# A layer-normed block on eight cores: the own tokens only centred, their 1/std moved onto later products, and the last quarter of a weight fold put behind the transposes

## The chip, the cores and the metric

The kernel runs on one Trainium2 chip, as one program on all 8 cores, each with its own 512 of the 4096 tokens. The time is that of the slowest core, in device microseconds (us). A core has TensorE (PE in the profile) for matrix products, VectorE (DVE), ScalarE (ACT), GpSimd (POOL) and SyncE, which here only issues DMAs. The engines run their own instruction streams and meet at semaphores.

## The reference

Each token (a row of 512 numbers) is layer-normed, goes through attention and through a gated feed-forward, and the product of the two is added to it:

```
xn  = (x - mean) / sqrt(var + 1e-5)
q, k = xn @ Wq.T, xn @ Wk.T                  # rank 64, the same scores for all 16 heads
attn = softmax(q @ k.T)                      # 2048 x 2048 per batch, 2 batches
s   = (attn @ (xn @ Wv.T)) @ Wo.T
g   = silu( (silu(xn @ w_gate.T) * (xn @ w_up.T)) @ w_down.T )   # hidden size 2048
out = x + s * g
```

As all heads share one attention matrix, `Wv` and `Wo` are folded into one 512 x 512 matrix ("the fold").

## The kernel before

**Tiling.** A core holds the 2048 tokens of its batch as 16 tiles of 128 (its own 512 tokens are tiles 0 to 3). Products are done in float32r with each operand split into a rounded part (`hi`, a copy by ScalarE) and the rest (`lo`, a subtraction by VectorE), and three matmuls (hi·hi, hi·lo, lo·hi) in the place of one. So nearly every operand costs ScalarE one copy and VectorE one subtraction. `copy` (L568) is ScalarE's helper and `rest` (L707) VectorE's; the rows of the trace under these lines are told apart by their tiles.

**The start.** `Wv` and `Wo` arrive in four quarters of the inner dimension, `fold_whole[:, 0..3]`. Quarters 0 to 2 are split and multiplied in parts (L368, L380). The own x tiles are loaded ahead of the fourth quarter, which arrives in three pieces and is multiplied unsplit, as f32 (`fold_whole_part`, L354, into PSUM banks 0 to 3). On VectorE the own tiles get their statistics (L728, L876); ScalarE takes the square root (L656), VectorE the reciprocal and one correction step (L747 to L750), and then writes each tile normalised in place (L756). TensorE does three of the four f32 products, the 16 transposes of the normalised tiles (`turn`, L387), and the fourth f32 product. ScalarE and VectorE copy the transposes out as `xt_own` hi and lo, and the gate product of hidden block 0 starts as they come (`first_gate`, L442).

**The stages.** The hidden dimension is worked in 16 blocks, `c` = 0 to 15. TensorE does `gate(c)`, `up(c)` and `down(c-1)`, 12 matmuls into one or four banks each. ScalarE applies SiLU to the gate bank (L672), VectorE multiplies it by the up bank (L918), and the product is split for `down(c)`. The next block's weights are loaded, and split on both engines, meanwhile. `gate(c+1)` waits until the gate bank has been read, `up(c+1)` until the up bank has been.

**Work beside the stages.** A table, `BESIDE`, written by `put(...)`, says at which place of which stage (GATE, UP, DOWN, REST) everything else is done, on each engine in its stream: statistics of the other 12 tiles, splitting the transposed x of the other tokens, the query and key products, the 16 score tiles with their running maximum, the maximum over all scores (`find_max`), the shift by it, the normalising of the other 12 tiles (L756 again), and the first exponentials. The 1/std of the other tokens comes from three Newton steps on GpSimd (L332 to L335), and it scales the scores' rows (L617).

**The end.** Attention over 16 key tiles (L521, 192 matmuls), with the last `down` among them, then the product with the fold, the gating, the residual and the store.

## Time and profile before

| | us |
|---|---|
| median of 3 runs | 227.76 (227.7 to 228.62) |
| the profiled execution, its own time | 228.1 |
| span of its slowest core (2) | 226.6 |
| spans of the others | 225.2 to 226.1 |
| TensorE busy on core 2 | 220.1 (97% of the span) |
| VectorE, ScalarE, GpSimd busy | 159.4, 113.9, 4.3 |

The span runs from a core's first instruction to its last; the profiled execution's time is 1.5 us above the longest span. Busy times of different engines overlap. A row of a timeline has its start, its length, engine, line, operation, what is written and read, how many instructions are merged in it, and in brackets how long the engine was idle before, and what released it. One f32 product of 128 x 512 stands as two records. Matmuls are pipelined and the length of one reaches into the next, so that starts, and not lengths, tell their pace.

### The profile page before, as it was taken

The numbers are of one execution on the slowest core, as the hardware profiler recorded it, in microseconds if no ns is written. First come the engines' busy times: TensorE is split into PE (matmuls) and PEld (weight loads), VectorE is DVE, ScalarE is ACT, GpSimd is POOL, SyncE is SP. The second block draws the span as 40 slices with busy tenths as digits, with TensorE's granted clock in tenths as the row PEclk, the third lists the DMA queues.
The fourth block names the chain that finished last, engine by engine and source line by source line (L and its number), as shares of the span: only waits on it lengthen the run. The fifth ranks groups of instructions, "written<-read, shape, count | busy, mean of one in ns | idle before, by whom it ended". The sixth has DMA issues, their size and how long they took to land.

```text
span 226.6 us, 3437 instructions; the slowest of 8 cores (225.2 to 226.6 us)
## 1 busy us (share of the span) xinstructions
PE 220.1 (97%) x986; PEld 181.9 (80%) x986; DVE 159.4 (70%) x297; ACT 113.9 (50%) x199; POOL 4.3 (2%) x20
## 2 busy tenths in 40 slices
PE   7699999999999999999999999999999999999994
PEld 7576888888888888888888888888888888888883
DVE  2485997986995957588986674988620899962255
ACT  4205887554664556563344288474316999302200
POOL 1000000000005000000000000000000000000000
PEclk9969999999999999999999999999999999999999
DMA  6999987795214030504404412422103900000013
GB/s 145 257 311 306 344 234 307 197 250 204 77 64 137 5 139 1 142 0 140 136 15 130 139 33 108 142 85 57 46 0 97 276 0 1 0 3 0 0 46 139
DMA packets 10193, 26.69 MB, mean 118 GB/s; under 512 B 960, under 2 KB 1984, under 8 KB 9536
## 3 DMA queue, kind: packets, MB, share of 16 engines
q1 hardware_dynamic: 9744, 25.17, 35.7%
q10 hardware_dynamic: 432, 1.31, 1.8%
q8 instruction: 8, 0.13, 0.2%
q14 instruction: 9, 0.07, 0.1%
HBM read 24.38 MB, written 2.10 MB: 117 GB/s over the span
## 4 chain that ended last, share of the span: by engine, by line
PE 94%; DMA 3%; DVE 0%; SPq 0%; ACT 0%; issue 0%; DVEq 0%; ACTq 0%
PE ps L347 43%; PE ps L475 19%; PE ps L521 19%; PE ps L380 3%; PE ps L426 3%; DMA fold_whole<-wvo 3%; PE ps L407 2%; PE ps L354 2%; PE ps L442 1%; PE ps L387 1%; SPq L276 0%; ACT fold_hi L568 0%; DVE g L945 0%; DVE x_res L948 0%; PE ps L395 0%
## 5 line engine op out<-in xcount | busy, mean ns | idle before, releaser
L475 PE MATMUL ps<-xt_own,gu_hi 128*128 128x512 f32 x128 | 39.5, 390 | 0.0
L347 PE MATMUL ps<-xt_own,gu_hi 128*128 128x512 f32 x120 | 36.9, 389 | 0.0
L707 DVE TENSOR_TENSOR gu_lo<-gu_whole,gu_hi 128x512 fp32r<-128x512 f32 x32 | 21.9, 687 | 13.1 <-ACT gu_hi L568 13.1
L475 PEld LDWEIGHTS ps<-xt_own,gu_hi 128*128 128x128 f32 x128 | 23.9, 188 | 5.0 <-issue 0.2
L568 ACT ACTIVATE gu_hi<-gu_whole 128x512 fp32r<-128x512 f32 x32 | 19.1, 624 | 14.9 <-DMA gu_whole<-wgu 14.9
L347 PEld LDWEIGHTS ps<-xt_own,gu_hi 128*128 128x128 f32 x120 | 22.5, 188 | 4.7
L475 PE MATMUL ps<-xt_own,gu_lo 128*128 128x512 f32 x64 | 24.9, 389 | 0.0
L347 PE MATMUL ps<-down_hi,gated_hi 128*128 128x512 f32 x64 | 24.9, 389 | 0.0
L347 PE MATMUL ps<-down_lo,gated_hi 128*128 128x512 f32 x64 | 24.9, 389 | 0.0
L347 PE MATMUL ps<-down_hi,gated_lo 128*128 128x512 f32 x64 | 24.9, 389 | 0.0
L521 PE MATMUL ps<-p_hi,xn_hi 128*128 128x512 f32 x64 | 24.9, 389 | 0.0
L521 PE MATMUL ps<-p_lo,xn_hi 128*128 128x512 f32 x64 | 24.9, 389 | 0.0
L521 PE MATMUL ps<-p_hi,xn_lo 128*128 128x512 f32 x64 | 24.9, 389 | 0.0
L347 PE MATMUL ps<-xt_own,gu_lo 128*128 128x512 f32 x60 | 23.4, 389 | 0.0
L568 ACT ACTIVATE gated_hi<-gated_whole 128x512 fp32r<-128x512 f32 x16 | 10.1, 631 | 17.2 <-DVE gated_whole L918 15.5
L860 DVE TENSOR_TENSOR p_sum<-p_sum,p_whole 128x512 f32<-128x512 f32 x15 | 10.3, 685 | 9.9 <-ACT p_whole L622 9.9
L672 ACT ACTIVATE silu<-ps 128x512 f32<-128x512 f32 x16 | 9.6, 598 | 10.1 <-PE ps L347 9.9
L475 PEld LDWEIGHTS ps<-xt_own,gu_lo 128*128 128x128 f32 x64 | 12.0, 188 | 2.5
L347 PEld LDWEIGHTS ps<-down_lo,gated_hi 128*128 128x128 f32 x64 | 12.0, 188 | 2.5
L521 PEld LDWEIGHTS ps<-p_lo,xn_hi 128*128 128x128 f32 x64 | 12.0, 188 | 2.5
L347 PEld LDWEIGHTS ps<-down_hi,gated_lo 128*128 128x128 f32 x64 | 12.0, 188 | 2.5
L521 PEld LDWEIGHTS ps<-p_hi,xn_lo 128*128 128x128 f32 x64 | 12.0, 188 | 2.5
(127 smaller groups left out, 375.4 us busy)
## 6 DMA issues: line engine op xcount, KB each, us to landing
gu_whole<-wgu SPq DMA_DIRECT2D x16, 512.0 KB, 4.9
down_whole<-wdown SPq DMA_DIRECT2D x16, 256.0 KB, 3.3
xn_whole<-x SPq DMA_DIRECT2D x3, 1024.0 KB, 11.2
xr_whole<-xt SPq DMA_DIRECT2D x2, 1024.0 KB, 17.4
fold_whole<-wvo SPq DMA_DIRECT2D x2, 512.0 KB, 7.5
xn_whole<-x SPq DMA_DIRECT2D x4, 256.0 KB, 9.2
fold_scratch<-fold_out SPq DMA_DIRECT2D x1, 1024.0 KB, 6.2
xr_whole<-xt ACTq DMA_DIRECT2D x1, 1024.0 KB, 8.1
```

The costliest lines, as they stand in the source:

```text
L347: ins = mm(dst, stat(a), mov(b), start=(first and i == 0), stop=(last and i == 2))
L354: mm(ps[:, k, :], fold_whole[:, KD - 1, WV, k * P:(k + 1) * P], fold_whole[:, KD - 1, WO, :], start=False, stop=True).then_inc(fold_done, 1)
L380: mm(ps[:, k, :], fold[a][:, j, WV, k * P:(k + 1) * P], fold[b][:, j, WO, :], start=False, stop=False)
L387: one = nc.tensor.transpose(ps[:, TURN_BANKS[k], t * P:(t + 1) * P], xn_whole[:, t, k * P:(k + 1) * P], ident[:])
L407: last = mm(ps[:, B_SIDE, :], wkk[:, k, :], (xr_hi, xr_lo)[b][n % 2][:, k, :], start=(k == 0 and b == HI), stop=(k == KD - 1 and b == LO))
L426: last = mm(ps[:, B_SIDE + j % 2, :], keys[:, j * P:(j + 1) * P], qs[:, h, :], start=(h == HI), stop=(h == LO))
L475: last = mm(ps[:, B_UP, :], (gu_hi, gu_lo)[a][c % 2][:, 1, k, :], xt_own[:, b, k, :], start=(k == 0 and i == 0), stop=(k == KD - 1 and i = ...
L521: last = mm(ps[:, B_AX + k, :], xn[a][:, j, k * P:(k + 1) * P], p[b][:, j, :], start=(j == 0 and i == 0), stop=(j == TILES - 1 and i == 2))
L568: return nc.scalar.activation(dst, src, ACT.Copy)
L672: nc.scalar.activation(silu[:, c % 2, :], ps[:, GATE_BANK[c], :], ACT.Silu).then_inc(silu_done, 1)
L707: return nc.vector.tensor_tensor(dst, whole, first.bitcast(F32), ALU.subtract)
L860: nc.vector.tensor_tensor(p_sum[:], p_sum[:], p_whole[:, j, :], ALU.add).then_inc(summed, 1)
```

## The change

The own x tiles are no longer normalised, only centred: the mean is subtracted, by GpSimd for tiles 0 to 2 (`CENTRED_BY_POOL = 3`) and by VectorE for tile 3. What stands in `xt_own` is thus not divided by std, and 1/std of the own tokens comes in later: as a row over tokens (`rstd_row`) onto the gate product (`scale_gate`, VectorE, for every c), onto the query product (`make_own`), as ScalarE's scale on the last SiLU, on the scores and on the split of p; the other 12 tiles are centred in the split for attention and never normalised in place. The up product stays without it, and the last SiLU's scale makes up for that. GpSimd makes the own 1/std (`own_deviation`) and lays it out (`lay_out_rstd`), VectorE spreads it to a row (`spread_rstd`). TensorE does the 16 transposes right behind the third quarter's parts, and then all four f32 products in a row (`fold_last`). The fourth quarter is loaded in one piece, the first gate and up weights in two. The first up product goes to bank 1. The places in `BESIDE` are moved.

```diff
+CENTRED_BY_POOL = 3
+HIGH_FIRST = (9, 11, 12, 13, 14,)
+LOW_FIRST = (9, 11, 13, 14,)
-put("stats", range(TT, TILES), (0, GATE), (0, DOWN), (2, UP), (2, DOWN), (3, DOWN), (4, GATE))
+put("stats", range(TT, TILES), (0, DOWN), (1, REST), (2, UP), (3, UP), (4, GATE), (5, UP))
...
-put("norm", range(TT, TILES), (4, DOWN), (6, DOWN), (7, UP), (8, UP), (8, DOWN), (9, DOWN), (10, DOWN), (12, UP),
-    (13, DOWN), (14, UP), (14, DOWN), (15, GATE))
...
@@ gpsimd
+            def centre(t):
+                pool.wait_ge(aggr_ready, t + 1)
+                nc.gpsimd.tensor_tensor(xn_whole[:, t, :], xn_whole[:, t, :], mv[:, t, 0:1].broadcast_to([P, DIM]),
+                                        ALU.subtract).then_inc(centred_pool, 1)
...
+            for t in range(CENTRED_BY_POOL):
+                centre(t)
+            pool.wait_ge(aggr_ready, TT)
+            own_deviation()
+            lay_out_rstd()
             other_deviations(1)
@@ tensor
             def turn(t):
 
-                pe.wait_ge(xn_ready, t + 1)
+                if t < CENTRED_BY_POOL:
+                    pe.wait_ge(centred_pool, t + 1)
+                else:
+                    pe.wait_ge(centred_dve, t - CENTRED_BY_POOL + 1)
...
             def gate(c):
                 pe.wait_ge(gu_lo_ready, 2 * c + 1)
-                wait(pe, silu_done, c)
+                if GATE_BANK[c - 1] == B_GATE:
+                    pe.wait_ge(gate_scaled, c)
...
-            for k in range(KD - 1):
-                fold_whole_part(k)
             for t in range(TT):
                 turn(t)
-            fold_whole_part(KD - 1)
+            fold_last()
             first_gate()
@@ scalar
             for c in range(HC):
+                if c in HIGH_FIRST:
+                    split_gu(c + 1, GATE)
                 beside(stages, (c, GATE))
-                act.wait_ge(gate_done, c + 1)
-                wait(act, mul_done, c - 1)
-                nc.scalar.activation(silu[:, c % 2, :], ps[:, GATE_BANK[c], :], ACT.Silu).then_inc(silu_done, 1)
+                act.wait_ge(gate_scaled, c + 1)
+                nc.scalar.activation(silu[:, c % 2, :], silu[:, c % 2, :], ACT.Silu).then_inc(silu_done, 1)
@@ vector
+            def scale_gate(c):
+
+                dve.wait_ge(gate_done, c + 1)
+                dve.wait_ge(rstd_row_ready, 1)
+                wait(dve, mul_done, c - 1)
+                nc.vector.tensor_tensor(silu[:, c % 2, :], ps[:, GATE_BANK[c], :], rstd_row[:], ALU.mult
+                                        ).then_inc(gate_scaled, 1)
...
-            statistics(0)
-            for t in range(1, TT):
+            for t in range(TT):
                 statistics(t)
-                aggregate(t - 1)
-            aggregate(TT - 1)
-            own_deviation()
-            for t in range(TT):
-                normalize(t)
+                aggregate(t)
+                if t >= CENTRED_BY_POOL:
+                    centre(t)
+            guess_own()
+            for k in range(KD - 1):
+                turn(k)
             split_gu(0, GATE)
-            for k in range(KD):
-                turn(k)
+            turn(KD - 1)
             split_gu(0, UP)
```

TensorE's stream at the start, before: the parts of the fold's third quarter, then the f32 products and the transposes.

```order
L380 MATMUL ps<-fold_lo,fold_hi 128x512 x4
L354 MATMUL ps<-fold_whole 128x512 x3
L387 MATMUL ps<-ident,xn_whole 128x128 x16
L354 MATMUL ps<-fold_whole 128x512
L442 MATMUL ps<-xt_own,gu0_hi 128x512
```

The same place after the change.

```order
L413 MATMUL ps<-fold_lo,fold_hi 128x512 x4
L429 MATMUL ps<-ident,xn_whole 128x128 x16
L419 MATMUL ps<-fold_whole 128x512 x4
L484 MATMUL ps<-xt_own,gu0_hi 128x512
```

Three f32 products have moved from ahead of the transposes to behind them; the number of matmuls is the same.

VectorE's stream between the last rest of the fold and the first transposes that it copies out, before.

```order
L728 BN_STATS stats<-xn_whole 128x6 x2
L876 BN_AGGR mv<-stats 128x2
L728 BN_STATS stats<-xn_whole 128x6
L876 BN_AGGR mv<-stats 128x2
L728 BN_STATS stats<-xn_whole 128x6
L876 BN_AGGR mv<-stats 128x2 x2
L747 RECIPROCAL rstd<-std 128x4
L748 SCALAR_TENSOR_TENSOR newton<-rstd 128x4
L749 SCALAR_TENSOR_TENSOR newton<-mv,newton 128x4
L750 SCALAR_TENSOR_TENSOR rstd<-newton,rstd 128x4
L756 TENSOR_SCALAR xn_whole<-xn_whole,mv,rstd 128x512 x4
L707 TENSOR_TENSOR gu0_lo<-gu0_whole,gu0_hi 128x512
```

The same place after the change.

```order
L785 BN_STATS stats<-xn_whole 128x6
L953 BN_AGGR mv<-stats 128x2
L785 BN_STATS stats<-xn_whole 128x6
L953 BN_AGGR mv<-stats 128x2
L785 BN_STATS stats<-xn_whole 128x6
L953 BN_AGGR mv<-stats 128x2
L785 BN_STATS stats<-xn_whole 128x6
L953 BN_AGGR mv<-stats 128x2
L803 TENSOR_SCALAR xn_whole<-xn_whole,mv 128x512
L808 RECIPROCAL rstd<-std 128x4
L764 TENSOR_TENSOR xt_own<-ps,xt_own 128x512 x3
```

Each mean follows its own statistics at once, three of the four writes of a tile and the three correction steps are gone from VectorE. GpSimd's stream there after the change (before, it had nothing between the identity matrix and its Newton steps):

```order
L324 AFFINE_SELECT ident<-ident 128x128
L337 TENSOR_TENSOR xn_whole<-xn_whole,mv 128x512 x3
L343 TENSOR_SCALAR var<-mv 128x4
L345 TENSOR_TENSOR newton<-rstd 128x4
L346 TENSOR_TENSOR newton<-newton,var 128x4
L347 TENSOR_SCALAR newton<-newton 128x4
L348 TENSOR_TENSOR rstd<-rstd,newton 128x4
L355 COPY own_cols<-rstd 32x4 x4
L358 COPY own_cols<-own_cols 32x16 x3
```

VectorE's stream after the change from the end of stage 8 into stage 9, with the maximum over all scores.

```order
L764 TENSOR_TENSOR gated0_lo<-gated0_whole,gated0_hi 128x512
L889 STREAM_TRANSPOSE turned<-run_max 128x512
L892 TENSOR_REDUCE quarter<-turned 128x16
L895 COPY quarters<-quarter 32x16 x4
L897 TENSOR_REDUCE whole_row<-quarters 32x16
L904 COPY whole_row<-whole_row 32x16 x3
L906 STREAM_TRANSPOSE max_row<-whole_row 128x512
L764 TENSOR_TENSOR gu0_lo<-gu0_whole,gu0_hi 128x512
L820 TENSOR_TENSOR silu<-ps,rstd_row 128x512
L921 TENSOR_TENSOR p_whole<-p_whole,max_row 128x512 x2
L997 TENSOR_TENSOR gated1_whole<-ps,silu 128x512
```

L820 is the new scaling of the gate product; before, `find_max` stood one stage earlier and no instruction of VectorE stood between the gate product and its SiLU.

## Rows read from the trace of the kernel before

**Rows 1.** The page: busy times of the slowest core.
```profile
PE 220.1 (97%) x986; PEld 181.9 (80%) x986; DVE 159.4 (70%) x297; ACT 113.9 (50%) x199; POOL 4.3 (2%) x20
```

**Rows 2.** Spans and mean granted TensorE clock of cores.
```profile
core 2: 226.6 us, clock 0.992
...
core 7: 226.1 us, clock 1.000
```

**Rows 3.** Core 2, who waited for whom on PE: us in total, times, longest.
```profile
PE ps L380 <- ACT fold_hi L568: 1.9, 1, 1.9
```

**Rows 4.** Core 7, timeline of PE at the start.
```profile
9.94 1.17 PE L380 MATMUL ps<-fold_hi 128*128 128x512 f32 x4 [1.89 <-ACT fold_hi L568]
...
14.57 1.07 PE L380 MATMUL ps<-fold_lo,fold_hi 128*128 128x512 f32 x4
16.49 2.81 PE L354 MATMUL ps<-fold_whole 128*128 128x512 f32 x6 [0.85 <-DMA fold_whole<-wvo]
19.14 1.91 PE L387 MATMUL ps<-ident,xn_whole 128*128 128x128 f32 x16
20.88 1.02 PE L354 MATMUL ps<-fold_whole 128*128 128x512 f32 x2
21.56 0.58 PE L442 MATMUL ps<-xt_own,gu_hi 128*128 128x512 f32 x1
24.50 0.63 PE L475 MATMUL ps<-xt_own,gu_hi 128*128 128x512 f32 x2
```

**Rows 5.** Core 7, timeline of DVE, the own tiles.
```profile
12.76 1.28 DVE L728 BATCH_NORM_STATS2 stats<-xn_whole 128x6 f32<-128x512 f32 x2
13.95 0.16 DVE L876 BATCH_NORM_AGGREGATE mv<-stats 128x2 f32<-128x6 f32 x1
...
15.27 0.37 DVE L876 BATCH_NORM_AGGREGATE mv<-stats 128x2 f32<-128x6 f32 x2
16.13 0.18 DVE L747 RECIPROCAL rstd<-std 128x4 f32<-128x4 f32 x1 [0.49 <-ACT std L656]
16.42 0.16 DVE L748 SCALAR_TENSOR_TENSOR newton<-rstd 128x4 f32<-128x4 f32 x1
...
17.23 1.92 DVE L756 TENSOR_SCALAR xn_whole<-xn_whole,mv,rstd 128x512 f32<-128x512 f32 x4
```

**Rows 6.** Core 2, timeline of PE at the start.
```profile
17.09 2.73 PE L354 MATMUL ps<-fold_whole 128*128 128x512 f32 x6
...
25.06 0.63 PE L475 MATMUL ps<-xt_own,gu_hi 128*128 128x512 f32 x2
```

**Rows 7.** Core 2, a window: busy of PE, PEld, DVE, ACT, POOL; PEclk, DMA, GB/s.
```profile
10.00:15.00 5.00, 5.00 (x15) 3.96 (x16) 4.90 (x11) 0.63 (x1) 0.00 (x0) 0.66 0.99 297
```

**Rows 8.** Core 7, windows, the same columns.
```profile
10.00:15.00 5.00, 5.00 (x22) 4.14 (x23) 4.77 (x11) 0.64 (x1) 0.00 (x0) 1.00 0.97 305
...
25.00:60.00 35.00, 35.00 (x156) 28.84 (x155) 30.04 (x50) 23.40 (x43) 0.00 (x0) 1.00 0.74 223
...
170.00:214.00 44.00, 44.00 (x196) 36.44 (x195) 27.99 (x52) 25.11 (x45) 0.00 (x0) 1.00 0.16 49
```

**Rows 9.** Core 2, timeline of POOL.
```profile
1.23 0.20 POOL L314 MEMSET ident<- 128x128 f32 x1
1.64 0.29 POOL L316 TENSOR_SCALAR_AFFINE_SELECT ident<-ident 128x128 f32<-128x128 f32 x1 [0.20 <-POOL ident L314]
67.60 0.63 POOL L332 TENSOR_TENSOR newton<-rstd 128x12 f32<-128x12 f32 x1 [65.67 <-DVE rstd L739]
68.37 0.21 POOL L333 TENSOR_TENSOR newton<-newton,var 128x12 f32<-128x12 f32 x1
```

**Rows 10.** Core 7, timeline of DVE, around the maximum over the scores.
```profile
101.01 0.69 DVE L707 TENSOR_TENSOR gated_lo<-gated_whole,gated_hi 128x512 fp32r<-128x512 f32 x1
101.61 0.71 DVE L818 STREAM_TRANSPOSE turned<-run_max 128x512 f32<-128x512 f32 x1
...
106.08 0.65 DVE L707 TENSOR_TENSOR xn_lo<-xn_whole,xn_hi 128x512 fp32r<-128x512 f32 x1
```

More of the change, by code:

```diff
@@ L87 @@
 XN_BESIDE = 8
-put("split_xn", range(XN_BESIDE), *[(c, GATE) for c in range(8, HC)])
+put("split_xn", range(XN_BESIDE), (7, GATE), (8, GATE), (9, REST), (10, GATE), (10, DOWN), (11, GATE), (12, REST), (14, DOWN))
 def build_program():
@@ L201, in build_program @@
         x_loaded = [sem(f"x_loaded{t}") for t in range(TT + BLOCKS - 1)]
-        wv_last_loaded = [sem(f"wv_last_loaded{i}") for i in range(2)]
+        gu_first_loaded = [sem(f"gu_first_loaded{i}") for i in range(2)]
         wqk_loaded = sem("wqk_loaded")
@@ L280, in _ @@
                 sp.dma_start(xn_whole[:, t, :], x[t]).then_inc(x_loaded[t], 16)
-            sp.dma_start(fold_whole[:, KD - 1, WO], wvo[KD - 1, :, WO]).then_inc(wvo_loaded[KD - 1], 16)
-            for i, half in enumerate(HALVES):
-                sp.dma_start(fold_whole[:, KD - 1, WV, half], wvo[KD - 1, :, WV, half]).then_inc(wv_last_loaded[i], 16)
-            load_gu(0)
+            load_wvo(KD - 1)
+            for part in (GATE, UP):
+                sp.dma_start(gu_whole[0][:, part], wgu[0, :, part]).then_inc(gu_first_loaded[part], 16)
             sp.dma_start(wqk_whole[:], wqk).then_inc(wqk_loaded, 16)
@@ L381, in fold_part, with fold_last @@
                        start=False, stop=False)
+            def fold_last():
+                pe.wait_ge(wvo_loaded[KD - 1], 16)
+                for k in range(KD):
+                    mm(ps[:, k, :], fold_whole[:, KD - 1, WV, k * P:(k + 1) * P], fold_whole[:, KD - 1, WO, :],
+                       start=False, stop=True).then_inc(fold_done, 1)
             def turn(t):
-                pe.wait_ge(xn_ready, t + 1)
+                if t < CENTRED_BY_POOL:
+                    pe.wait_ge(centred_pool, t + 1)
+                else:
+                    pe.wait_ge(centred_dve, t - CENTRED_BY_POOL + 1)
                 for k in range(KD):
@@ L467, in up @@
             def up(c):
-                wait(pe, mul_done, c)
+                if c == 0:
+                    pe.wait_ge(fold_copied, 2)
+                elif UP_BANK[c - 1] == B_UP:
+                    pe.wait_ge(mul_done, c)
                 for k in range(KD):
@@ L570, in split_gu @@
             def split_gu(c, part):
-                act.wait_ge(gu_loaded[c % 2], 16 * (c // 2 + 1))
+                if c == 0:
+                    act.wait_ge(gu_first_loaded[part], 16)
+                else:
+                    act.wait_ge(gu_loaded[c % 2], 16 * ((c + 1) // 2))
                 copy(gu_hi[c % 2][:, part], gu_whole[c % 2][:, part]).then_inc(gu_hi_ready, 1)
@@ L594, in make_keys @@
                 act.wait_ge(keys_done, n)
-                wait(act, k_sum_ready, n - 1)
+                if n == 1:
+                    act.wait_ge(own_lo, 1)
+                else:
+                    act.wait_ge(k_sum_ready, n - 1)
                 copy(k_low[:], ps[RANK:P, B_SIDE, :]).then_inc(k_low_ready, 1)
@@ L640, in _ @@
             stages = {"load_x": load_x, "split_x": split_x, "centre_wk": centre_wk, "store_fold": store_fold,
-                      "keys": make_keys, "keys_split": split_keys, "own": make_own, "scores": scores,
+                      "keys": make_keys, "keys_split": split_keys, "own_split": split_own, "scores": scores,
                       "exp": exponentials, "split_p": split_p, "split_xn": split_xn}
@@ L907, in _ @@
                                     ).then_inc(wk_added, 1)
+            spread_rstd()
             split_gu(1, GATE)
-            split_gu(1, UP)
             for c in range(HC):
+                if c in LOW_FIRST:
+                    split_gu(c + 1, GATE)
                 beside(stages, (c, GATE))
-                if 0 < c < HC - 1:
+                scale_gate(c)
+                if c == 0:
+                    split_gu(1, UP)
+                elif c < HC - 1 and c not in LOW_FIRST:
                     split_gu(c + 1, GATE)
```

188 lines of the change are left out of this document (114 added, 74 removed).

## The prediction, made before the changed kernel ran

> **What bounds the kernel now.** I read the busy times first: TensorE is busy for 220.1 of the 226.6 us of the slowest core, every other engine for less than three quarters [rows 1]. Next, who waited for whom on TensorE: behind its warm-up there is one wait in the whole span, 1.9 us for the rounded part of the fold's second quarter [rows 3]. The windows of core 7 say the same of the stages and of attention: 35.00 of 35 us and 44.00 of 44 us busy [rows 8]. So from the first gate product on TensorE has no idle time, and this change takes no matmul away. What it can give lies ahead of the first up product, which starts at 24.50 on core 7 [rows 4] and at 25.06 on core 2 [rows 6]. The spans differ by the same 0.5 us, 226.1 and 226.6 [rows 2]: whatever moves that start moves the end.
>
> The timeline of that start comes next, on two cores, since they are held by different things. On core 7 the parts of the third quarter end at about 15.5 (they start at 14.57, four of them at the pace of the rows), TensorE waits 0.85 us for the fourth quarter, and then works without a gap: three f32 products 2.65 us (16.49 to 19.14), the transposes 1.74, the fourth product 0.68, the first gate 2.94 [rows 4]. Core 2 had its clock at half speed for part of 10 to 15, mean 0.66, and core 7 at 1.00 [rows 7, 8]; there the parts end only at 17.09, when everything had landed, and nothing waits [rows 6].
>
> **The sum is made on the profiled execution**, 228.1 us, 1.5 above its longest span. The median of the three runs is 227.76, so 0.34 lower; a run in which no core loses what core 2 lost would have its slowest core near 226.1, core 7's span, plus 1.5 = 227.6, which is about that median.
>
> **The head, step by step, on core 7.** The statistics start at 12.76, as before: what stands ahead of them is not touched. Two of them take until 13.95, some 0.6 each in a row [rows 5]. Now each mean follows its own tile at once and waits for it: 0.66 for the statistics, 0.11 for the semaphore (the reciprocal ends at 16.31 and its follower starts at 16.42), 0.16 for the mean [rows 5]. The first mean is there at 13.7, the others every 0.86: 14.55, 15.4, 16.3 (the last was 15.64 before, so 0.6 later). VectorE then centres tile 3, 0.1 and 0.5: 16.9 (1.92 us for four such tiles, rows 5).
>
> GpSimd centres tiles 0 to 2, and no row shows it at such a shape. From below: it will hardly beat VectorE's 0.65 for a subtraction of 128 x 512 [rows 10]. From above: 0.29 for 128 columns with one input [rows 9] is at most 1.16 for 512, and twice that, 2.3, if two inputs cost double. I take 1.15, since the one row with one input and one output gives that, fixed part included. Its first instruction of a kind took 0.63 where a later one took 0.21 [rows 9]; I add 0.3 for that once. Three tiles from 13.8: 13.8 + 0.3 + 3 x 1.15 + 0.1 = 17.65.
>
> The Trainium skill, GPSIMD Engine Reference, section Elementwise — side-by-side cycle accounting, gives about 2.6 cycles per element for a two-input operation there against 1 on VectorE. By it and the 1.2 GHz of that page one tile is an estimated 1.11 us and tile 2 is ready at 17.5; by scaling VectorE's row it would be ready with tile 3, and the sign of the head would turn. No run so far shows which.
>
> TensorE: its parts end at 15.5, transposes of tiles 0 and 1 run as they come, tile 2's starts at 17.75, and a tile's four take 1.74 / 4 = 0.44 [rows 4]: the transposes end at 18.6. Then four f32 products, 2.65 + 0.68 = 3.3, and the first gate, 2.94. The copies of the transposes lie beside the f32 products now: ScalarE needs about 0.5 each and VectorE 0.6, four of them and the split of the gate weights are 3.1 us and more against 3.3, with the gate's later steps as further cover; if that cover failed it would cost some 0.3. The up product starts at 18.6 + 3.3 + 2.9 = 24.9, against 24.50: **+0.4 us**. What is saved, the wait of 0.85 for the load and the reciprocal's chain from 15.64 to 17.23 that nothing had to hide but this, is given to GpSimd: the new wait on TensorE is for the centred tiles.
>
> On core 2: the parts end at 17.09 again, tile 2 is ready at 12.54 + 4.9 = 17.4 and is asked for at 17.09 + 0.88 = 17.97. No wait; the same matmuls in another order: **0**.
>
> If neither GpSimd nor anything else held TensorE, the up product would start on core 7 at 15.5 + 1.74 + 3.3 + 2.94 = 23.5, **-1.0 us**. That is the most the change can give there, and on core 2 nothing.
>
> **The own 1/std.** It left the chain ahead of the transposes. GpSimd makes it after its third tile: five small operations at 0.21 to 0.63 with 0.15 between, then seven copies of at most that size, done by 17.65 + 5 = 22.7 at the latest [rows 9]. VectorE's spread of it, one transpose of 0.71 [rows 10], and the scaling of the first gate product are asked for at 24.9. Nothing on TensorE waits for that product for 5.5 us. I put 0.
>
> **The stages.** VectorE gets 16 scalings of the gate product (0.6 from start to start, as 101.01 to 101.61 in rows 10) and loses 12 normalisings of about 0.46 (1.92 / 4 a tile, less the overlap): +9.6 - 5.5 = +4 us on 159.4 [rows 1], in some 140 us with room for it: it was busy 30.0 of 35 us at its fullest [rows 8]. But SiLU now stands behind VectorE, in order. What is queued behind the waiting scaling is the up product's multiplication and the next weights' rests; who waits is ScalarE's SiLU and, for the bank, `gate(c+1)`, which TensorE reaches one `up` and one `down` later, 24 matmuls = 5.4 us. The tightest place is stage 8 to 9. VectorE has 6 base operations, 6 running maxima, one rest, 13 x 0.6 to 0.7 = 8.3, and the maximum over the scores, 101.61 to 106.08 = 4.5 [rows 10]: 12.8 us. TensorE has 36 matmuls of 0.228 and 12 of the scores, 10.9. So VectorE is 1.9 late, and one rest of gate weights stands ahead of the scaling: 2.5 late of 5.4 allowed. Stage 9 has 12 operations, 7.3 of 8.2. Nothing reaches TensorE: 0, with up to 2 us if some load or ScalarE comes late there.
>
> **Attention.** The rests of p take a third operand; VectorE is busy 28.0 of 44 us there [rows 8]. 0. The end is the same.
>
> **Sum.** +0.4 on a core without the early clock loss, 0 on one with it. From 228.1 and from 227.76 that is 228.1 and 228.15 at most; the early clock loss is not in every run, and core 7's load was late for a reason that no longer counts. I say **228.0 us**, own range 227.4 to 228.7.
>
> **Rivals.**
>
> A. GpSimd is as quick as VectorE. Then tile 3, at 16.9, is the last: transposes end at 17.4, the up product starts at 17.4 + 3.3 + 2.9 = 23.7, -0.8. For it: 0.21 for 12 columns [rows 9] is mostly fixed. Against: 0.29 for 128 columns, no faster than VectorE's rate. Time 227.76 - 0.8 = 227.0; up to 226.7 if the load's lateness alone had made core 7 the slowest.
>
> B. The clock falls ahead of the f32 products. TensorE has from 15.5 to 18.6 only 1.74 us of transposes and 1.4 of waits. Core 2 waited 1.9 us [rows 3] and fell to half, that is 1.2 GHz of 2.4, so that its parts ended at 17.09 where core 7's, begun within 0.01 us of the same time, ended at 15.5: 1.6 us. Core 7 waited 1.89 [rows 4] and did not fall [rows 8]. So such a wait decides by chance, and eight cores now have one more, of which the slowest counts. From 1.4 us of waiting between transposes it may decide. Price 1.6 on top of 0.4: 227.6 + 2.0 = 229.6. This is the case on the other side.
>
> The Trainium skill, TensorE: Matmul & The Clock Gate, section Why this matters for your kernels, warns of idle gaps between bursts of matmuls for this reason; core 2's row agrees and core 7's shows that it need not happen.
>
> C. VectorE comes late in the stages, at 8 to 10, by more than the 5.4 us or at the rests of the weights: one wait of 1 to 2 us, time 228.0 + 1.2 = 229.2. Against: 2.5 of 5.4.
>
> D. Nothing holds TensorE at all: the cap, 227.76 - 1.0 = 226.8.
>
> **How the numbers follow.** Forecast 0.54, A 0.13, B 0.19, C 0.09, D 0.05. Half a per cent, 1.1 us, is what a measurement tells from no change. Even D is hardly faster than that: all of D's weight and half of A's, for the cases at its low end and a before that measures high, give faster 0.12. Slower than 228.9: most of B and C, and the forecast with a tile of 1.5 us or more on GpSimd: 0.28. The rest, 0.60, is no change. The range leaves out slower tiles than 1.7 us and the coincidence of B and C: 226.8 to 229.7.
>
> **What would show it.** GpSimd's three instructions, 1.15 us each, and a wait of TensorE for them of 1 to 1.5 us in place of that for the load; the f32 products starting near 18.6 on core 7's like, and the up product near 24.9. A: the wait is for VectorE's tile 3. B: a granted clock below 1 between 15 and 22 on some core, f32 products at half their pace. C: any idle time of TensorE behind 30 us. Wrong altogether would be a gain of over 1.3 us, since no wait of that size is there to be taken, or a TensorE that is idle in attention.

## The result, and the profile after

The changed kernel is slower: its time over that of the kernel before is 1.015, with a 95% interval of 1.0109 to 1.0191. In microseconds it took 231.44, 231.73 and 231.96, against 227.7 to 229.13 for the kernel before (median 228.19); three more runs of it, near 248.5, and one of the kernel before (248.66) had cores on a lower clock for most of the span and are left out of every ratio and median here. The forecast was 228.0, range 226.8 to 229.7, "no change"; the profiled execution missed it by 3.4 us on the slow side.

The profiled execution took 231.44 us, with these spans and clocks of the cores:

```profile
core 0: 226.3 us, clock 1.000
core 1: 229.9 us, clock 0.998
core 2: 229.8 us, clock 1.000
...
core 5: 228.9 us, clock 0.998
...
core 7: 229.3 us, clock 1.000
```

Cores 4 and 6 took 226.3 us and core 3 228.5. Before, the cores lay within 1.4 us of each other (225.2 to 226.6). Now they lie 3.6 apart at a full clock: something waits on some cores and not on others. The page's busy times, of core 1:

```profile
PE 221.5 (96%) x986; PEld 181.1 (79%) x986; DVE 165.3 (72%) x298; ACT 116.3 (51%) x199; POOL 11.0 (5%) x35
```

TensorE has the same 986 matmuls and VectorE is busy 5.9 us more than in [rows 1], where +4 was counted. The time is in TensorE's waits. The waits of core 2 (waiting instruction, what it waited for, total us, times, longest):

```profile
PE ps L385 <- DVE gu_lo L764: 1.9, 2, 1.6
...
PE ps L413 <- ACT fold_hi L612: 1.0, 1, 1.0
PE ps L449 <- DVE xr_lo L764: 0.5, 1, 0.5
PE ps L565 <- issue: 0.4, 1, 0.4
PE ps L429 <- POOL xn_whole L337: 0.3, 1, 0.3
```

Before, behind the warm-up, [rows 3] was the only wait of that core. `L413` is the same wait as there, in the fold, and `L429` the transposes waiting for GpSimd. The others are new and stand in the stages and at the start of attention, where the forecast said 0.

To see how much each part took I split each core's span at the start of its first up product. Ahead of it lies the head, behind it "the body". In the body I list every place where two matmuls start more than 0.15 us further apart than their usual 0.228; the number is that excess.

| core | head, before | head, after | body, before | body, after | gaps in the body after (at, us) |
|---|---|---|---|---|---|
| 0 | 23.84 | 23.91 | 201.6 | 202.4 | 124 (.31), 165 (.38) |
| 1 | 23.69 | 25.62 | 201.5 | 204.3 | 59 (.89), 73 (.66), 127 (.31), 169 (.24) |
| 2 | 25.06 | 23.93 | 201.5 | 205.9 | 57 (1.77), 72 (.67), 126 (.48), 135 (.25), 168 (.53) |
| 3 | 24.11 | 23.97 | 201.5 | 204.5 | 58 (1.37), 72 (.66), 126 (.31), 135 (.17) |
| 4 | 23.69 | 24.12 | 201.5 | 202.2 | 71 (.26), 124 (.30) |
| 5 | 24.04 | 25.85 | 201.5 | 203.0 | 72 (.69), 127 (.30) |
| 6 | 23.97 | 23.93 | 201.5 | 202.3 | 83 (.36), 124 (.30) |
| 7 | 24.50 | 25.30 | 201.6 | 204.0 | 59 (.93), 73 (.69), 127 (.31), 136 (.24) |

Before, no core had such a gap. After, every core has, 0.7 to 4.4 us of body in all, and that is the loss. The listed gaps are most of it (3.7 of 4.4 on core 2); the rest is in gaps too small for the list. The late heads of cores 1, 5 and 7 add little to the time: core 2, with a head of 23.93, has a span of 229.8, where the slowest core has 229.9.

**The gap at 57 to 59.** Core 2's TensorE and VectorE there:

```profile
57.52 0.39 PE L385 MATMUL ps<-down_hi,gated_lo 128*128 128x512 f32 x1
...
58.56 0.69 DVE L764 TENSOR_TENSOR gu_lo<-gu_whole,gu_hi 128x512 fp32r<-128x512 f32 x1 [4.26 <-ACT gu_hi L612]
...
59.52 0.70 PE L385 MATMUL ps<-xt_own,gu_hi 128*128 128x512 f32 x2 [1.60 <-DVE gu_lo L764]
```

`gate(4)` waits for the rests of its weights, VectorE had been idle for 4.26 us and waited for ScalarE's copy of them. So the culprit isn't VectorE. ScalarE and SyncE on core 2:

```profile
48.43 0.38 SPq L271 DMA_DIRECT2D gu_whole<-wgu  x1
48.46 0.35 ACTq L632 DMA_DIRECT2D xr_whole<-xt  x1
...
57.83 1.15 ACT L612 ACTIVATE gu_hi<-gu_whole 128x512 fp32r<-128x512 f32 x2 [2.80 <-DMA gu_whole<-wgu]
```

ScalarE on core 0:

```profile
54.70 1.14 ACT L612 ACTIVATE gu_hi<-gu_whole 128x512 fp32r<-128x512 f32 x2
```

On core 2 the copy waited 2.80 us for the load of the weights, on core 0 it did not. The first two lines of core 2 suggest why: SyncE issues the weights of stage 4 at 48.43, and ScalarE issues `load_x`, the last 1 MB of transposed x, at 48.46. On core 0 the two are as close (48.42 and 48.23), so that it is not certain to do harm. What differs is how long the weights took to land. This view gives the size of a load and the us from its issue to its landing, of core 2 and then of core 0:

```profile
gu_whole<-wgu SPq DMA_DIRECT2D x1, 512.0 KB, 9.3
...
gu_whole<-wgu SPq DMA_DIRECT2D x1, 512.0 KB, 6.1
```

On the four cores with the gap (1, 2, 3 and 7) it was 8.4 to 9.3 us, on the others 6.1 to 7.6. In the kernel before it was 5.6 to 6.2 on all eight. There, on core 2, the two issues stood 3.8 us apart, x first:

```profile
45.84 0.34 ACTq L585 DMA_DIRECT2D xr_whole<-xt  x1
...
49.61 0.69 SPq L262 DMA_DIRECT2D gu_whole<-wgu  x1
```

The change had moved `load_x` from (2, UP) to (3, GATE) in `BESIDE`. The gap at 72 is at the keys of the last block, where TensorE waits for `xr_lo`, VectorE's rest of that x. It comes with and without a gap at 57 (cores 4 and 5 have none there).

**The gap at 124 to 127.** Core 2:

```profile
124.19 0.69 DVE L820 TENSOR_TENSOR silu<-ps,rstd_row 128x512 f32<-128x512 f32 x1
...
124.98 0.63 ACT L729 ACTIVATE silu<-silu 128x512 f32<-128x512 f32 x1 [3.09 <-DVE silu L820]
...
125.51 1.14 ACT L612 ACTIVATE gu_hi<-gu_whole 128x512 fp32r<-128x512 f32 x2
...
126.23 0.69 DVE L764 TENSOR_TENSOR gu_lo<-gu_whole,gu_hi 128x512 fp32r<-128x512 f32 x1 [1.35 <-ACT gu_hi L612]
...
127.18 0.69 PE L385 MATMUL ps<-xt_own,gu_hi 128*128 128x512 f32 x2 [0.32 <-DVE gu_lo L764]
```

This is a chain over three engines. VectorE comes to the scaling at 124.19, behind shifts and rests of x. ScalarE has waited 3.09 us for it, with the copy of the next gate weights queued behind its SiLU. VectorE in turn waits for that copy, and TensorE for the rest. The matmuls wait although neither VectorE nor ScalarE is full: each is idle for a part of it.

**The gap at 165 to 169.** At the start of attention the multiplication by the up bank ends late, and TensorE needs the bank:

```profile
167.89 0.69 DVE L997 TENSOR_TENSOR gated_whole<-ps,silu 128x512 f32<-128x512 f32 x1 [0.90 <-ACT silu L729]
...
169.04 0.47 PE L565 MATMUL ps<-p_hi,xn_hi 128*128 128x512 f32 x1 [0.37 <-issue]
```

The scaling of block 15 had started at 166.30 on that core, behind two splits of p. That the bank is what L565 waited for is my reading of the two ends (168.6 and 169.0); the row names no engine.

**The gap at 83**, here on core 6 alone, is of the same kind: TensorE's score product needs a bank of PSUM that ScalarE has not copied out, because the copy (`p_whole`) stands behind a SiLU that waited for the scaling. It is clearest in the run of experiment 1, core 4, where it is 0.83:

```profile
82.25 0.63 ACT L731 ACTIVATE silu<-silu 128x512 f32<-128x512 f32 x1 [3.47 <-DVE silu L822]
...
84.26 0.70 PE L470 MATMUL ps<-qs,keys 128*128 128x512 f32 x2 [0.67 <-ACT p_whole L668]
```

**The head.** Core 0's VectorE, GpSimd and TensorE:

```profile
12.51 0.69 DVE L785 BATCH_NORM_STATS2 stats<-xn_whole 128x6 f32<-128x512 f32 x1
...
13.63 3.04 POOL L337 TENSOR_TENSOR xn_whole<-xn_whole,mv 128x512 f32<-128x512 f32 x3 [11.69 <-DVE mv L953]
...
16.28 0.67 DVE L803 TENSOR_SCALAR xn_whole<-xn_whole,mv 128x512 f32<-128x512 f32 x1
...
16.82 1.06 PE L429 MATMUL ps<-ident,xn_whole 128*128 128x128 f32 x8 [0.35 <-POOL xn_whole L337]
17.71 3.60 PE L419 MATMUL ps<-fold_whole 128*128 128x512 f32 x8
21.09 0.47 PE L484 MATMUL ps<-xt_own,gu_hi 128*128 128x512 f32 x1
```

GpSimd takes 3.04 us for three tiles, and TensorE waits for it as forecast (0.35 us here; 1.9 us in three pieces on core 7, whose statistics start late). From the first statistics to the first up product it is 23.91 - 12.51 = 11.4 us, and on every core of the profiled execution within 0.1 of that. Before it was 11.0 to 11.7, and 12.5 on core 2 with its loss of clock. The head is unchanged but for that. Cores 1, 5 and 7 start their body late (25.3 to 25.85) because their statistics start late, at 13.9 to 14.4:

```profile
13.90 0.69 DVE L785 BATCH_NORM_STATS2 stats<-xn_whole 128x6 f32<-128x512 f32 x1 [1.53 <-DMA xn_whole<-x]
```

That is core 7, waiting for its own x. In the later runs it befell other cores (core 0 in experiment 1, core 5 in experiment 4, cores 4, 5 and 7 in experiment 9) or none, and in experiment 2, on the kernel before, core 1 (13.50), so it is taken as chance in the first loads. That it is chance alone is not shown: the change also altered the first loads, and starts later than 13.5 are seen only with it.

### The profile page after: what moved, and what is told of

It is laid out like the page before. It is cut to its first block, busy times and chain, and to the rows that moved or that the text cites. A ratio compares the mean times of both kernels' runs of the same rounds, so it can differ in the third digit from the quotient of the medians.

```text
span 229.9 us, 3466 instructions; the slowest of 8 cores (226.3 to 229.9 us)
## 1 busy us (share of the span) xinstructions
PE 221.5 (96%) x986; PEld 181.1 (79%) x986; DVE 165.3 (72%) x298; ACT 116.3 (51%) x199; POOL 11.0 (5%) x35
## 4 chain that ended last, share of the span: by engine, by line
PE 84%; DVE 5%; DMA 4%; issue 2%; ACT 1%; POOL 1%; SPq 1%; DVEq 0%; ACTq 0%; POOLq 0%
PE ps L385 39%; PE ps L565 19%; PE ps L521 17%; DMA fold_whole<-wvo 4%; PE ps L468 3%; PE ps L449 2%; PE ps L419 1%; PE ps L484 1%; POOL xn_whole L337 1%; DVE stats L785 1%; ACT gu_hi L612 1%; DVE xr_lo L764 1%; DVE gated_lo L764 1%; DVE gated_whole L997 0%; PE ps L429 0%
## 5 line engine op out<-in xcount | busy, mean ns | idle before, releaser
L729 ACT ACTIVATE silu<-silu 128x512 f32<-128x512 f32 x16 | 10.1, 631 | 36.1 <-DVE silu L820 36.1
L565 PE MATMUL ps<-p_hi,xn_hi 128*128 128x512 f32 x64 | 25.0, 391 | 0.1
L565 PE MATMUL ps<-p_hi,xn_lo 128*128 128x512 f32 x64 | 24.9, 389 | 0.0
L565 PE MATMUL ps<-p_lo,xn_hi 128*128 128x512 f32 x64 | 24.9, 389 | 0.0
L565 PEld LDWEIGHTS ps<-p_hi,xn_hi 128*128 128x128 f32 x64 | 12.0, 188 | 3.0 <-issue 0.5
L385 PEld LDWEIGHTS ps<-down_hi,gated_hi 128*128 128x128 f32 x64 | 12.0, 188 | 2.6
L565 PEld LDWEIGHTS ps<-p_lo,xn_hi 128*128 128x128 f32 x64 | 12.0, 188 | 2.5
L565 PEld LDWEIGHTS ps<-p_hi,xn_lo 128*128 128x128 f32 x64 | 12.0, 188 | 2.5
```

Of the source, the lines that this page charges most:

```text
L385: ins = mm(dst, stat(a), mov(b), start=(first and i == 0), stop=(last and i == 2))
L565: last = mm(ps[:, B_AX + k, :], xn[a][:, j, k * P:(k + 1) * P], p[b][:, j, :], start=(j == 0 and i == 0), stop=(j == TILES - 1 and i == 2))
L729: nc.scalar.activation(silu[:, c % 2, :], silu[:, c % 2, :], ACT.Silu).then_inc(silu_done, 1)
```

## The experiments

Each set of runs has its own runs of the kernel before, with medians of 227.95 (experiments 1, 2, 4 and 5), 228.07 (6 to 9) and 228.8 us (3 and 10).

**1. The load of x behind the weights, in one queue.**

```diff
-put("load_x", [3], (3, GATE))
@@ sync
                 load_gu(c)
+                if c == 4:
+                    sp.wait_ge(keys_done, 1)
+                    sp.dma_start(xr_whole[1][:], xt[2]).then_inc(xr_loaded[1], 16)
```

> The changed kernel, with one load moved: the 1 MB of transposed x for the last key block is issued by SyncE right behind the load of the gate and up weights of block 4, in the same queue, and no longer by ScalarE at about the same moment in a queue of its own. Theory L (the two loads share the DMA engines, the weights land late, ScalarE and VectorE stand still for them, and TensorE waits at the start of gate(4) and at the last key product): ScalarE's wait for these weights, up to 2.8 us in the changed kernel, falls under 0.5 us on every core, TensorE's gaps near 58 and 73 us (1.76 and 0.66 us on core 2) are gone, and the slowest core is 1.5 to 2.5 us shorter, the time near 229.5. Theory V (VectorE's added scalings make it late by themselves): the gaps stay within 0.5 us of what they were, time 231 to 232.

230.05 us (229.21 to 231.2), ratio 1.0084 (1.0037 to 1.0131), so 1.5 us less than the changed kernel by the ratios (uncertain by 1.4). The gap at 57 is gone on all eight cores, and so it is in every later run that has this edit. The weights of stage 4 now land 3.5 to 6.2 us after their issue. Core 2's copies of the weights stand in a row with the SiLU ahead of them, without a wait:

```profile
55.35 0.63 ACT L731 ACTIVATE silu<-silu 128x512 f32<-128x512 f32 x1 [2.77 <-DVE silu L822]
55.88 1.14 ACT L614 ACTIVATE gu_hi<-gu_whole 128x512 fp32r<-128x512 f32 x2
```

At 71 to 73 at most 0.47 is left. In sum over the cores that is 0.86 us, where the changed kernel had 3.63: most of the later gap came from the load too. Other gaps grew: the one at 83 is there on two cores (0.8 each), and those at attention are up to 1.02 on seven, so that bodies are still 202.2 to 205.1.

**2. The kernel before, with that load moved as the change moved it.**

```diff
-put("load_x", [3], (2, UP))
+put("load_x", [3], (3, GATE))
```

> The kernel before, with only that load placed where the change puts it: at the gate place of stage 3 in place of the up place of stage 2, some 3.5 to 5 us later. Theory L: on several cores ScalarE waits 1 to 3 us for the weights of block 4 and TensorE gets a gap of 0.5 to 2 us at or behind 57 us, so this kernel is 0.3 to 0.9% slower than the kernel before. Theory V: no gap on TensorE over 0.3 us and the same time within 0.3%, since VectorE has no scaling to do here.

233.53 us, ratio 1.0256 (1.0216 to 1.0296): far more than expected, and not by the expected wait. In this kernel the splits of that x stand right behind its load in ScalarE's order, and ScalarE waited for the x itself:

```profile
56.44 1.15 ACT L568 ACTIVATE xr_hi<-xr_whole 128x512 fp32r<-128x512 f32 x2 [7.25 <-DMA xr_whole<-xt]
...
60.40 0.70 PE L347 MATMUL ps<-xt_own,gu_hi 128*128 128x512 f32 x2 [2.31 <-DVE gu_lo L707]
```

The gap was 2.5 to 3.4 us, on every core. Then, on seven of them, the clock fell. Core 2 in windows (PE, PEld, DVE, ACT, POOL busy; granted clock, DMA share, GB/s):

```profile
55.00:58.00 3.00, 3.00 (x14) 2.24 (x12) 0.82 (x2) 1.53 (x3) 0.00 (x0) 1.00 0.20 64
58.00:62.00 4.00, 1.69 (x6) 1.33 (x6) 3.58 (x6) 3.92 (x8) 0.00 (x0) 0.89 0.50 197
62.00:66.00 4.00, 4.00 (x14) 3.12 (x13) 3.97 (x8) 0.63 (x1) 0.00 (x0) 0.68 0.00 0
```

In the last of them matmuls start 0.43 us apart, at 1.2 GHz, where they had 0.228 before the gap. Six cores lost 1.5 to 2 us on top of the gap so and core 5 3.0, with mean clocks of 0.993 and less; core 0, with a gap of 3.28, lost nothing and kept 1.000. The run shows what this load's place can cost. It doesn't show that the changed kernel's gap comes from it, because the wait is another.

**3. The load ahead of the weights, in one queue**, made after the second for that reason: the edit of the first with the load one line higher, ahead of `load_gu(4)`.

> The changed kernel, with the load of the last transposed x (1 MB) issued by SyncE just ahead of the weights of stage 4, in one queue with them. Theory (the load takes the DMA engines from the weights): now the whole load stands ahead of them, so that ScalarE waits longer for gu(4) than in the changed kernel (2.8 us on core 2, none on core 0) and does so on every core: a gap of TensorE of 2 to 3.5 us at 57 to 59 on all 8 cores, median 232 to 235, ratio 1.018 to 1.03. Rival (the load does no harm by its bytes; the gap of the changed kernel comes from ScalarE's issuing it, or from its order of splits): as with the load behind the weights, no gap at 57 and 229.5 to 230.5.

There is no ratio, because in each of the nine runs at least two cores had a mean granted clock of 0.88. In the profiled run these were cores 0 and 1; of the other six (0.985 and more) all have the gap at 57 to 59, of 0.57, 0.92, 1.34, 2.01, 2.09 and 2.4 us, where only three of these six had it in the changed kernel. Their weights took 7.7 to 9.5 us to land. ScalarE on core 7:

```profile
58.26 1.15 ACT L614 ACTIVATE gu_hi<-gu_whole 128x512 fp32r<-128x512 f32 x2 [3.03 <-DMA gu_whole<-wgu]
```

The place and the "every core" held, the size was less than the 2 to 3.5 expected. With the load behind the weights the gap is gone, on all 56 cores of the seven runs that have it there; beside them it comes on four of eight cores in the changed kernel and on six of eight in experiment 4, ahead of them on all six that can be read. The load delays the weights, and not by being issued by ScalarE, as here SyncE issues it.

**4. The order in the stages.** The next gate weights ahead of the scaling in stage 10 too, and the splits of p for tiles 2 and 3 later:

```diff
-HIGH_FIRST = (9, 11, 12, 13, 14,)
-LOW_FIRST = (9, 11, 13, 14,)
+HIGH_FIRST = (9, 10, 11, 12, 13, 14,)
+LOW_FIRST = (9, 10, 11, 13, 14,)
-put("split_p", range(EXP_BESIDE), (EXP_AT + 1, REST), (EXP_AT + 2, REST))
+put("split_p", range(EXP_BESIDE), (EXP_AT + 1, REST), (EXP_AT + 3, REST))
```

> The changed kernel with two places of its order changed and the load left alone: in stage 10 ScalarE and VectorE split the gate weights of block 11 ahead of the scaling and the SiLU, as they do in stages 9 and 11, and the splits of p for tiles 2 and 3 come behind the last up product's multiplication. Theory L and its second part (gate(11) waits for a chain from VectorE's scaling through ScalarE's SiLU and copy back to VectorE; attention's start waits for the last scaling, SiLU and multiplication, which stand behind these splits): the gaps near 124 (0.31 us) and 165 (0.38 us on core 0) go, the ones near 58 and 73 stay, slowest core 0.5 to 0.9 us shorter, time near 230.9. If VectorE is simply overloaded from stage 8 on, the gaps move by a stage and the time stays within 0.3 us of the changed kernel.

230.88 us, ratio 1.0134 (1.0098 to 1.017). The gap at 165 is gone on all cores, the one at 124 on six of eight (0.31 and 0.46 are left on the other two); those at 57 (0.5 to 1.7) and 72 (0.7) stayed, on six cores. Cores 3 and 4, on which the load did no harm, had no gap and bodies of 201.5 and 201.4: so the two mechanisms are separate, and without both the body is that of before. The 0.4 us of the ratios is within their intervals; what speaks for this explanation is the gaps.

**5. Both edits.**

> The changed kernel with both: the load behind the weights, and the two places of the order. Theory L: TensorE has no gap over 0.2 us behind the first up product on any core, the rest of the span is 201.5 to 201.8 us from there as in the kernel before, and the time is that of the start alone: 227.5 to 229, within 0.5% of the kernel before. Theory V: gaps of over 1 us in sum are left, time above 230.

228.9 us (ten runs, 228.33 to 229.89), ratio 1.0046 (1.0024 to 1.0069). So these two repairs take back 1.04 of the 1.5 per cent, 2.4 us. Bodies are 201.5 to 203.1, so over the expected 201.5 to 201.8 on four cores, and five cores have a gap of more than the expected 0.2. The largest gap left is core 5's at 132.5, 0.94 us:

```profile
130.84 0.63 ACT L614 ACTIVATE gu_hi<-gu_whole 128x512 fp32r<-128x512 f32 x1 [3.83 <-DMA gu_whole<-wgu]
...
131.58 0.69 DVE L766 TENSOR_TENSOR gu_lo<-gu_whole,gu_hi 128x512 fp32r<-128x512 f32 x1 [2.00 <-ACT gu_hi L614]
...
132.86 0.68 DVE L822 TENSOR_TENSOR silu<-ps,rstd_row 128x512 f32<-128x512 f32 x1
```

Putting the weights ahead of the scaling has its own price: where their load is late, the scaling waits for it, though it needs no weights, and `gate(c+1)` waits for the scaling to free the bank.

**6. The same, with no weights ahead of the scaling at all:** `HIGH_FIRST = ()` and `LOW_FIRST = ()`.

> The kernel with both mends (load behind the weights, splits of p behind the last up product), but in no stage are the next gate weights split ahead of the scaling and SiLU. Theory C (what is left of the loss, 0.1 to 1.4 us a core, comes from the stages 9 to 14, where the scaling and SiLU stand in one row with splits that wait for loads or for each other): without the rule the chain VectorE scaling, SiLU, copy of the weights, rest of the weights comes after the late VectorE in stages 9 to 14, three or more gaps of 0.2 to 1.5 us there, slowest core 0.5 to 3 us longer than with it, time 229.5 to 231.5. If waiting for the loads ahead of the scaling is the larger harm (core 1 waited 5.1 us for one load at 135), it is as fast or faster: 228.3 to 228.9.

234.06 us, ratio 1.0276 (1.0256 to 1.0295), more than expected. Every core has gaps near 116 (1.25 to 1.44), 126 (0.4), 135 (0.4 to 0.6), 151 (1.3 to 2.0) and 160 (0.2 to 0.35). Core 2:

```profile
115.22 0.65 DVE L822 TENSOR_TENSOR silu<-ps,rstd_row 128x512 f32<-128x512 f32 x1
...
115.97 0.63 ACT L731 ACTIVATE silu<-silu 128x512 f32<-128x512 f32 x1 [6.37 <-DVE silu L822]
...
116.51 0.61 ACT L614 ACTIVATE gu_hi<-gu_whole 128x512 fp32r<-128x512 f32 x1
```

Behind the maximum over the scores VectorE reaches the scaling at 115.22, and ScalarE's next copies stand behind a wait of 6.37 us. With the chain in its bare form the body is 4 us longer than with both repairs. So the three-engine chain is what those two tuples hold off.

**7. The same as 5, without the scaling.** `scale_gate` is left out and SiLU reads the bank, so the gate product isn't multiplied by 1/std.

```diff
-                act.wait_ge(gate_scaled, c + 1)
-                nc.scalar.activation(silu[:, c % 2, :], silu[:, c % 2, :], ACT.Silu).then_inc(silu_done, 1)
+                act.wait_ge(gate_done, c + 1)
+                wait(act, mul_done, c - 1)
+                nc.scalar.activation(silu[:, c % 2, :], ps[:, GATE_BANK[c], :], ACT.Silu).then_inc(silu_done, 1)
```

> The kernel with both mends and without the multiplication of the gate product by the row of 1/std: ScalarE's SiLU reads the gate product from PSUM, as in the kernel before, so that this factor of the result is left out. Nothing else is changed. Theory C: the step on VectorE between gate product and SiLU is what is left of the cost: TensorE has no gap over 0.15 us behind the first up product on any core, the rest of the span from there is 201.5 to 201.7 us, and the time is 227.3 to 228.1, at or up to 0.3% under the kernel before. Rival: the other moved work (keys, scores, maximum one stage later, rests with a third operand) is to blame, and the gaps near 70, 132 and 141 stay, time 228.5 to 229.

228.31 us, ratio 1.0018 (0.9999 to 1.0037), a little above the expected time; bodies 201.4 to 202.4. The gaps that version 5 had at 83, from 132 to 141 and at 156 are gone. Two at 148 (0.33 and 0.60) are not. There `gate(c+1)` waits for the SiLU to free its bank, and the SiLU starts late, at 147.96, behind the first exponentials in ScalarE's stream. Core 6:

```profile
147.96 0.60 ACT L732 ACTIVATE silu<-ps 128x512 f32<-128x512 f32 x1
...
148.70 0.70 PE L387 MATMUL ps<-xt_own,gu_hi 128*128 128x512 f32 x2 [0.43 <-ACT silu L732]
```

Those at 70 (0.44 and 0.69, on two cores) stay as well: there TensorE waits for `xr_lo`, whose splits the change moved to stages 4 and 5, and it is no matter of the scaling. What the scaling and its chain cost when the two repairs are in is 0.28 points, 0.6 us, uncertain by 0.7; the gaps that go with it say more than the ratio. And even with the work left out, the changed head gives no gain over the kernel before.

**8. Two tiles by GpSimd instead of three**, and VectorE's statistics and means interleaved as before, on the version of 5.

```diff
-CENTRED_BY_POOL = 3
+CENTRED_BY_POOL = 2
-            for t in range(TT):
+            statistics(0)
+            for t in range(1, TT):
                 statistics(t)
-                aggregate(t)
-                if t >= CENTRED_BY_POOL:
-                    centre(t)
+                aggregate(t - 1)
+            aggregate(TT - 1)
+            for t in range(CENTRED_BY_POOL, TT):
+                centre(t)
```

> The kernel with both mends, with the start changed: VectorE interleaves statistics and means as in the kernel before, GpSimd centres tiles 0 and 1 and VectorE tiles 2 and 3. By the rows of the changed kernel (1.0 us a tile on GpSimd, 0.67 on VectorE, last mean 3.0 instead of 3.6 us behind the first statistics) the fourth tile is ready 4.3 us behind the first statistics and the first up product starts 11.0 us behind them instead of 11.4 on every core. Time 0.2 to 0.5 us under e4_both, 228.5. If GpSimd and VectorE slow each other (VectorE took 0.67 for a tile beside GpSimd against 0.48 alone), the start stays at 11.4 and so does the time.

229.05 us, ratio 1.0059 (1.0031 to 1.0088), no different from 5. From the first statistics to the first up product it is now 11.2 us on seven cores, not the 11.0 expected (core 1 lost some of its clock in the fold and took 12.3). GpSimd and VectorE on core 5:

```profile
13.89 2.04 POOL L339 TENSOR_TENSOR xn_whole<-xn_whole,mv 128x512 f32<-128x512 f32 x2 [11.96 <-DVE mv L955]
...
15.37 1.24 DVE L805 TENSOR_SCALAR xn_whole<-xn_whole,mv 128x512 f32<-128x512 f32 x2
```

GpSimd is ready at 15.9 now, and VectorE, at 0.6 a tile, is the last at 16.6. So the split into three and one was within 0.2 us of the better one.

**9. Three f32 products ahead of the transposes again**, on the version of 5.

```diff
+            fold_last(range(KD - 1))
             for t in range(TT):
                 turn(t)
-            fold_last()
+            fold_last(range(KD - 1, KD))
```

> The kernel with both mends, but with three of the four f32 products ahead of the transposes again, as in the kernel before. It measures by itself what the order of transposes and f32 products is worth. By the rows: the products start when the fourth quarter has landed, 3.1 to 3.7 us behind the first statistics, and the first up product then starts 11.3 to 11.9 us behind them instead of 11.4: 0 to 0.5 us later on most cores, time 228.9 to 229.4, within noise of e4_both. If the transposes ahead are what gains, it is slower by over 0.7 us.

232.66 us, ratio 1.0209 (1.016 to 1.0257): 3.7 us above version 5, so the expected 0 to 0.5 was wrong. On core 7 the transposes run from 19.46 to 21.1, the fourth f32 product from 21.21, and then:

```profile
24.58 0.47 PE L486 MATMUL ps<-xt_own,gu_hi 128*128 128x512 f32 x1 [2.35 <-DVE gu_lo L767]
```

Before, the first gate followed on the fourth product at once [rows 4]. VectorE makes the rest of the gate weights behind three of the transposes' rests in the changed kernel. That is free with 3.4 us of f32 products on TensorE meanwhile, but not with 0.7. From statistics to up product it is 13.2 us on core 7, up to 14.1 on four others, and 15.0 to 16.0 on cores 0, 2 and 5, whose mean clocks are 0.991 to 0.993. All eight cores waited 2.35 us ahead of the gate, and two of them (0 and 2) then lost the clock as well. Core 5 had lost it earlier, in the fold.

**10. The same, with the copies in the old order too:** on ScalarE the first block of the fold and the gate weights ahead of the four transposes, on VectorE the rest of the gate weights ahead of them.

> The version with both repairs and three f32 products ahead of the transposes, and now the copies in the old order too: ScalarE stores the first block of the fold and splits the first gate weights ahead of the four transposes, VectorE makes that rest ahead of them. Theory (the 3 us lost with the f32 products ahead came from the copies that stand between the transposes and the first gate, not from the products' place): the first gate starts within 1 us of the transposes' end, the first up product 11.2 to 12.2 us after the first statistics, median 228.4 to 229.8, ratio 1.002 to 1.008. Rival (transposes ahead are themselves worth 2 us or more): 231 or more, as with the products ahead alone (232.66).

230.29 us beside a kernel before of 228.8, ratio 1.0062 (1.0038 to 1.0086): the ratio as expected, the time above the expected range as that set's kernel before was. Core 7:

```profile
18.35 1.91 PE L431 MATMUL ps<-ident,xn_whole 128*128 128x128 f32 x16
...
20.10 1.02 PE L421 MATMUL ps<-fold_whole 128*128 128x512 f32 x2
20.77 0.58 PE L486 MATMUL ps<-xt_own,gu_hi 128*128 128x512 f32 x1
```

The gate is back behind the product at once, 11.5 us from statistics to up product on this core, and 10.5 to 12.3 on the others. So the loss of experiment 9 was the order of the copies, with the clock that the wait cost on top; transposes first or products first, each with its own order of copies, make no measurable difference (1.0046 and 1.0062).

## Why the prediction was wrong

**The head: the mechanism held, one term was too large, and with it the sign.** Forecast: +0.4 on a core like 7, 0 on core 2. Core 7's own time from statistics to up product went from 11.75 to 11.40. The mechanism was as put: TensorE waits for GpSimd, and the f32 products cover the copies. The mis-sized term is GpSimd's: "1.15 each and 0.3 for the first" was 3.75 us for three tiles and was 3.04, 1.01 a tile with no start-up to be seen. With it 12.1 us from statistics to up product becomes 11.4, which is what came; before it was 11.0 to 11.7. So the head's change is about 0 over the cores, and experiment 8 says that another split gives 0.2 more. The Trainium skill, GPSIMD Engine Reference, section Elementwise — side-by-side cycle accounting, had led to an estimate of 1.11 us a tile; the trace has 1.01, a tenth less.

Rival B did not come: in the profiled execution no core's mean clock fell under 0.998. A wait of 1.2 us for GpSimd on core 7, the longest of its three, left it at 1.000. Rival A asked for GpSimd at VectorE's pace, 0.65 a tile, and D for no wait at all; both fell with 1.01.

**The stages: this is the step that failed.** The forecast said "Nothing reaches TensorE: 0", and it was 0.7 to 4.4 us a core. It did allow up to 2 us "if some load or ScalarE comes late there", at stages 8 and 9, but gave that no place in the sum. It failed in three places.

First, of the moves in `BESIDE` I weighed only what they put on VectorE. `load_x` moves a megabyte's issue on ScalarE's queue from 3.8 us ahead of the weights of stage 4 to the same moment. The row was there to be read in the trace of before, and the prediction has no term for it. Experiments 1 and 3 show the cause by the gap, which follows the place of the load; its size by the ratios is 1.5 us, uncertain by 1.4, the largest part.

Second, I took VectorE's lateness as the only thing to add up, 2.5 us of 5.4 allowed, and let `gate(c+1)` wait for the bank alone. The bank was free in time. What came late were the weights: copy behind SiLU, SiLU behind scaling, scaling behind VectorE's queue, and the rest behind the copy. SiLU once stood behind TensorE only. Now VectorE is in the chain at both ends, and each handing over costs its own 0.1 to 0.3 us on top of the work. I had named "the next weights' rests" as queued behind the scaling and did not follow ScalarE's copies, queued behind SiLU. Rival C had this kind (VectorE late at the rests of the weights) at 0.09, one wait of 1 to 2 us at stages 8 to 10. It came at the gates of blocks 11 and 12 and at attention, in sizes of 0.2 to 0.5 each, and on core 6 at the scores (the gap at 83). Experiments 4 to 7 bear it out: 6.37 us of ScalarE's wait without the order of weights first, and none of the gaps from 116 to 141 without the scaling.

Third, attention: "0", by VectorE's 28.0 of 44 us busy. The average was right and its first 2 us were not: the splits of p stand ahead of the last scaling. 0.2 to 0.5 us.

In ratios, times 228: 3.4 us lost; 2.4 come back with the load behind the weights and the order mended; 0.6 more without the scaling (uncertain by 0.7); 0.4, with an interval that just holds 0, stay open. Part of those are the gaps at 70, at the moved splits of x, and at 148, behind the exponentials. That the parts add is not shown: the two single repairs gave 1.5 and 0.4, both together 2.4, each uncertain by 1.1 to 1.4 us.

No version beat the kernel before. Its TensorE was gapless from 24 us on, and the head had by the forecast's sum at most 1.0 us to give; no version's time shows any of it.

## What to carry to other kernels

When a table of places is rewritten, follow each DMA issue in it first: what else is issued then, how large it is, and which consumer behind it has no slack. When an operation on a second engine is put between a producer and its old consumer, count the chain through what is queued behind the consumer, not only the new engine's load; here a 0.6 us operation on an engine with a quarter of its time free opened gaps in an engine that had none. And where the order of the copies follows the order of the products, move both or neither.

## What the runs showed of the hardware

- GpSimd's subtraction of a broadcast column from 128 x 512 takes 1.01 us a tile, three in a row 3.04; VectorE's for one tile takes 0.67 from start to end, and two in a row 1.24.
- Two loads issued together can cost the small one most. In the changed kernel the weights of stage 4 (0.5 MB) and 1 MB of x are issued within 0.3 us of each other, and on all eight cores the weights land last, 6.1 to 9.3 us after their issue (on core 2 9.3, where x took 9.1). With x behind them in the same queue they take 3.5 to 6.2 us (experiment 1), with x ahead of them 7.7 to 9.5 (experiment 3, cores 2 to 7). Why the cores differ isn't known.
- An idle TensorE can lose its clock in the middle of a kernel too: after 2.5 to 3.4 us without work seven of eight cores ran matmuls 0.43 us apart for a while, and the eighth, idle for 3.28, did not. With the load ahead of the weights, gaps of 2.4 and 2.0 us cost two cores the same, and one of 2.1 cost the third nothing. In experiment 9 all eight cores waited 2.35 us ahead of the first gate, and two of them lost it.
